# Joined attention-weight transposes, normalisation ahead of the sine products, and the last feed-forward block worked into the last attention stages

**Profiler page.** How to read it: one execution, slowest core, us unless ns; L and a number is a source line. 1 busy time by engine, 2 the same in 40 slices (tenths; PEclk the granted TensorE clock), 3 DMA queues, 4 the chain that set the end, 5 groups by cost and what they waited for, 6 DMA issues and landing times. The chain is left out here.

```text
span 1062.2 us, 16929 instructions
## 1 busy us (share of the span) xinstructions
PE 979.7 (92%) x4989; PEld 824.4 (78%) x4989; DVE 784.5 (74%) x1683; ACT 538.9 (51%) x1218; POOL 478.6 (45%) x468
## 2 busy tenths in 40 slices
PE   4688966799999999999999999999999999999986
PEld 3577645578888888888888878888888888888975
DVE  6779867677878686868787868787778777787535
ACT  4559843445454544454455444545545454545522
POOL 1723452655444463546353635463544354443304
PEclk9899996999999999999999999999999999999998
DMA  9328961211100111011000100110111010001032
GB/s 333 114 70 292 402 228 69 77 40 41 31 21 11 41 30 33 1 51 31 21 21 31 30 22 22 30 31 21 31 30 31 11 40 23 7 4 40 10 90 80
DMA packets 36503, 67.49 MB, mean 64 GB/s; under 512 B 4381, under 2 KB 5417, under 8 KB 36409
## 3 DMA queue, kind: packets, MB, share of 16 engines
q1 hardware_dynamic: 32400, 57.90, 16.8%
q0 software_dynamic: 1280, 4.20, 1.2%
q10 hardware_dynamic: 2728, 4.24, 1.1%
HBM read 52.16 MB, written 14.16 MB: 62 GB/s over the span
## 5 line engine op out<-in xcount | busy, mean ns | idle before, releaser
L1144 POOL TENSOR_TENSOR ropes<-ropes 128x512 f32<-128x512 f32 x80 | 104.5, 1306 | 232.8 <-DVE ropes L1304 232.8
L1219 ACT ACTIVATE pr<-PS,nmax 128x384 f32<-128x384 f32 x256 | 146.6, 580 | 120.7 <-DVE nmax L1319 120.6
L1231 ACT ACTIVATE pT_hi<-PS 128x512 fp32r<-128x512 f32 x192 | 107.1, 593 | 161.1 <-PE PS L1454 161.1
L1340 DVE TENSOR_TENSOR pT_lo<-PS,pT_hi 128x512 fp32r<-128x512 f32 x192 | 126.7, 688 | 56.4 <-ACT pT_hi L1231 54.9
L66 PE MATMUL PS<-xT_hi,wp_hi 128*128 128x512 f32 x384 | 151.4, 394 | 10.3 <-DVE ropes L1304 5.3
L68 PE MATMUL PS<-xT_hi,wp_lo 128*128 128x512 f32 x384 | 151.9, 396 | 0.0
L67 PE MATMUL PS<-xT_lo,wp_hi 128*128 128x512 f32 x384 | 151.9, 395 | 0.0
L1304 DVE TENSOR_TENSOR ropes<-PS,sin 64x512 f32<-64x512 f32 x160 | 110.2, 689 | 5.0
L1454 PE MATMUL PS<-ident,pr 128*128 128x128 f32 x768 | 106.1, 274 | 6.4 <-issue 5.3
L1454 PEld LDWEIGHTS PS<-ident,pr 128*128 128x128 f32 x768 | 88.5, 140 | 29.3 <-issue 18.0
L66 PE MATMUL PS<-wo_hi,oT_hi 128*128 128x512 f32 x256 | 105.6, 413 | 0.0
(11 more groups left out here) (253 smaller groups left out, 2195.0 us busy)
## 6 DMA issues: line engine op xcount, KB each, us to landing
raw<-in_attn_w SPq DMA_DIRECT2D x80, 256.0 KB, 2.7
raw<-in_expert_w SPq DMA_DIRECT2D x32, 256.0 KB, 6.0
x<-in_expert_w SPq DMA_DIRECT2D x28, 256.0 KB, 6.1
x<-in_x SPq DMA_DIRECT2D x16, 256.0 KB, 5.1
x_slots<-y ACTq DMA_DIRECT2D x1, 3840.0 KB, 12.2
xn<-x_slots SPq DMA_DIRECT2D x15, 256.0 KB, 6.2
expert_out<-y SPq DMA_DIRECT2D x15, 256.0 KB, 6.6
x_spill<-x SPq DMA_DIRECT2D x8, 256.0 KB, 2.0
```

Source lines behind the costliest of these rows:

```text
L1144: pool.tensor_tensor(full[m % 2][:, :], full[m % 2][:, :], rot[m % 2][:, :], ALU.add).then_inc(roped, 1)
L1219: act.activation(pr[par][:, h, :], PS[:, SC[h], 0:WIN], ACT.Exp, bias=nmax[par][:, h:h + 1], scale=-1.0, accum_out=rsum[par][:, h:h + 1]). ...
L1231: act.activation(pT[0][:, c, :], PS[:, bank, :], ACT.Copy).then_inc(pT_hi, 1)
L1340: dve.tensor_tensor(pT[1][:, c, :], PS[:, bank, :], f32(pT[0][:, c, :]), ALU.subtract).then_inc(pT_lo, 1)
```

**Old kernel.**

| what | value |
|---|---|
| median of 3 runs | 1064.1 us |
| profiled execution, its time | 1063.96 us |
| profiled execution, its span | 1062.2 us |
| PE busy | 979.7 us (92%), 4989 matmuls |
| DVE busy | 784.5 us (74%) |
| ACT busy | 538.9 us (51%) |
| POOL busy | 478.6 us (45%) |
| mean granted clock of TensorE | 0.981 of full |

**Computes.**

```python
xn = layernorm(x)
# attention: 32 query heads, 8 key/value heads, D = 128, rotary embedding
q = q * cos + rotate_half(q) * sin          # k likewise
scores = q @ k.T / sqrt(D)
scores = where(abs(i - j) < 128, -inf, scores)
s = concat(softmax(scores) @ v) @ Wo.T
# feed-forward: a base product and eight weighted low-rank products
base = xn @ W_base.T + b_base
gate = softmax(xn @ W_gate.T); thr = sigmoid(xn @ W_thr + b_thr) * 0.125
adapted = gate - thr
w = adapted * (adapted >= 0); w = w / sum(w)   # a sum of 0 counts as 1
moe = einsum('ner,ne,eor->no', xn @ A_w.T, w, B_w) * 2.0
x = x + s * silu(base + moe)
```

**Patch.** Block B: the three chunks of a stage's transposes are issued together, ahead of the output projection, in the order 2, 0, 1 and into three banks; the third is the score bank of head 2, whose next score product then waits for the low half of chunk 2. On VectorE the cosine product of the first rotary embedding of a stage stays ahead of the normalisation, and its two sine products move behind it. Block C is gone as a block. Its small products move four stages forward (one pair's last stage and the last pair's first), its gate arithmetic goes to the second stage of the last pair, with the sigmoid made from an exponential, and its base and low-rank products go where projections stood. The row products run on GpSimd for six row tiles and on VectorE for two; the bias and the tiles of x are loaded while attention still runs; the last output projection is done in two halves of 256 columns that are multiplied with the gate straight from PSUM. Functions that move nearly as they were (`gate_shift`, `adapt`) and ScalarE's order are left out below.

```diff
-        block_b(nc, A, sem, sb, PS, ident, xT, kept)
-        block_c(nc, A, sem, sb, PS, ident, xT, kept, x1_rows, x1_stored)
+        block_b(nc, A, sem, sb, PS, ident, xT, kept, x1_rows, x1_stored)
...
-        SC, TW, OB = (0, 1, 2, 0), 3, 7
-        WB0, KQ0, PT0, WD0, WF0 = RAW_SLOTS, 2, 2, NT, 1
+        SC, TW, OB = (0, 1, 2, 0), (3, 4, 2), 7
+        HT = (3, 4)
+        TURN_ORDER = (2, 0, 1)
+        WB0, KQ0, WD0, WF0 = RAW_SLOTS, 2, NT, 1
+        CHUNKS = TB - 1
...
-        FFN_SPLITS = {(2, 1): (0, 1), (2, 2): (2, 3), (3, 0): (4, 5), (3, 1): (6, 7), (3, 2): (8,)}
+        FFN_SPLITS = {(2, 0): (0, 1), (2, 1): (2, 3), (2, 2): (4, 5), (2, 3): (6, 7), (3, 0): (8,)}
+        LAST_PAIR = PP * TURNS - 1
+        LAST_STAGE = TB * (LAST_PAIR + 1) - 1
+        FFN_ORDER = (0, 1, 2, 3, NT - 1, 4, 5, 6)
+        HELD = FFN_ORDER.index(NT - 1)
+        ON_POOL = NT - 2
+        LAST_BANKS = (OB, SC[0])
...
+            sp.wait_ge(v_turned, LAST_PAIR + 1)
+            sp.dma_start(bias, A["base_b"].partition_broadcast(P).rearrange("p o n -> p (o n)")).then_inc(bias_in, 16)
+            sp.wait_ge(x1_stored, 16 * NT)
+            sp.wait_ge(sb_full, GQ * TB * LAST_PAIR)
+            for n in range(X1_SLOTS):
+                load_x1(n)
+            for n, t in enumerate(FFN_ORDER[:-1]):
+                sp.wait_ge(summed, n + 1)
+                if n != HELD:
+                    sp.dma_start(out_rows[t], attn[:, t, :]).then_inc(stored, 16)
+                if n + X1_SLOTS < NT:
+                    load_x1(n + X1_SLOTS)
+            for n, (t, cols) in enumerate(((NT - 1, slice(0, D // 2)), (FFN_ORDER[-1], slice(0, D)), (NT - 1, slice(D // 2, D)))):
+                sp.wait_ge(summed, NT + n)
+                sp.dma_start(out_rows[t][:, cols], attn[:, t, cols]).then_inc(stored, 16)
+            sp.wait_ge(stored, 16 * (NT + 1))
...
+            def hidden_rows():
+                pool.wait_ge(ad_ready, 1)
+                pool.wait_ge(wb_lo, WB0 + ATTN_TILES + 2 * KD)
+                for b in range(BATCH):
+                    rows = slice(TB * b, TB * (b + 1))
+                    pool.tensor_tensor(hw[:, rows, :].rearrange("p t (e r) -> p t e r", e=E1),
+                                       kept.small[:, rows, E1 + 1:].rearrange("p t (e r) -> p t e r", e=E1),
+                                       ad[:, rows, :].unsqueeze(3).broadcast_to([P, TB, E1, R1]), ALU.mult).then_inc(hw_ready, 1)
+            def gate_rows(n):
+                t = FFN_ORDER[n]
+                pool.wait_ge(g_ready, n + 1)
+                if TB <= t < NT - 1:
+                    pool.wait_ge(wo_done, WD0 + TB * LAST_PAIR + t - TB + 1)
+                pool.tensor_tensor(attn[:, t, :], attn[:, t, :], g[:, t, :], ALU.mult).then_inc(gated, 1)
...
+            def gate_exps():
+                act.wait_ge(shifted, 1)
+                act.activation(th[:, :], kept.small[:, :, E1], ACT.Exp, bias=ntb[:, 0:1], scale=-1.0).then_inc(ex_ready, 1)
+                act.activation(ex[:, :, :], ad[:, :, :], ACT.Exp).then_inc(ex_ready, 1)
+            def hidden_high(b):
+                act.wait_ge(hT_full, b + 1)
+                act.activation(hT[0][b][:, :], PS[:, HT[b], :], ACT.Copy).then_inc(hT_hi, 1)
+            def silu(n):
+                t = FFN_ORDER[n]
+                act.wait_ge(z_ready, n + 1)
+                act.activation(g[:, t, :], g[:, t, :], ACT.Silu).then_inc(g_ready, 1)
...
-            def rope(gg, pp, j):
+            def rope_cos(gg, pp, j):
                 m, p = (NPROJ - 1) * pp + j, PP * gg + pp
                 dve.wait_ge(proj_full, NPROJ * p + j + 1)
                 dve.wait_ge(kq_lo, KQ0 + kq_before(p, j))
                 dve.tensor_tensor(full[m % 2][:, :], PS[:, PJ + j % 2, :], cos[:, :], ALU.mult).then_inc(rope_read, 1)
+            def rope_sin(gg, pp, j):
+                m = (NPROJ - 1) * pp + j
...
+            def gate_shift():
+                dve.wait_ge(small_done, NT)
+                dve.wait_ge(tb_in, 16)
+                gl = kept.small[:, :, 0:E1]
+                step(dve.tensor_scalar(ntb[:, :], tbias[:, :], -1.0, None, ALU.mult), wait=False)
+                step(dve.tensor_reduce(m8[:, :], gl, AX.X, ALU.max))
+                dve.tensor_tensor(ad[:, :, :], gl, wide(m8), ALU.subtract).then_inc(shifted, 1)
...
+            def hidden_low(b):
+                dve.wait_ge(hT_hi, b + 1)
+                dve.tensor_tensor(hT[1][b][:, :], PS[:, HT[b], :], f32(hT[0][b][:, :]), ALU.subtract).then_inc(hT_lo, 1)
+            def add_bias(n):
+                t = FFN_ORDER[n]
+                dve.wait_ge(base_full, n + 1)
+                dve.wait_ge(bias_in, 16)
+                dve.tensor_tensor(g[:, t, :], PS[:, PJ + n % 2, :], bias, ALU.add).then_inc(z_ready, 1)
+            def add_x1(n):
+                t = FFN_ORDER[n]
+                if n < ON_POOL:
+                    dve.wait_ge(gated, n + 1)
+                else:
+                    dve.wait_ge(g_ready, n + 1)
+                    step(dve.tensor_tensor(attn[:, t, :], attn[:, t, :], g[:, t, :], ALU.mult))
+                dve.wait_ge(x1_in[n % X1_SLOTS], 16 * (n // X1_SLOTS + 1))
+                dve.tensor_tensor(attn[:, t, :], attn[:, t, :], x1[n % X1_SLOTS][:, :], ALU.add).then_inc(summed, 1)
+            def last_rows(half):
+                t, cols = NT - 1, slice(half * D // 2, (half + 1) * D // 2)
+                dve.wait_ge(wo_full, WF0 + LAST_STAGE + half + 1)
+                step(dve.tensor_tensor(scaled[:, cols], PS[:, LAST_BANKS[half], cols], g[:, t, cols], ALU.mult))
+                dve.wait_ge(summed, HELD + 1)
+                dve.tensor_tensor(attn[:, t, cols], attn[:, t, cols], scaled[:, cols], ALU.add).then_inc(summed, 1)
             def turn(gg, last):
                 for pp, i, stage_follows, pair_follows in stages(last):
+                    ending = in_last(pp, last)
                     ra, rb = ROPES[i] if pair_follows else (None, None)
                     if stage_follows:
                         maxima(gg, *following(pp, i), (0, 1, 2))
                         inverses(gg, *following(pp, i), 0)
+                    if ending and i == 1:
+                        gate_shift()
+                    if stage_follows:
                         maxima(gg, *following(pp, i), (3,))
                     if ra is not None:
-                        rope(gg, pp + 1, ra)
+                        rope_cos(gg, pp + 1, ra)
                     if stage_follows:
                         inverses(gg, *following(pp, i), 1)
                         norm_last(gg, *following(pp, i))
+                    if ra is not None:
+                        rope_sin(gg, pp + 1, ra)
+                    if ending and i == 2:
+                        for b in range(BATCH):
+                            hidden_low(b)
+                    if ending and i == TB - 1:
+                        add_bias(3)
+                        add_x1(0)
+                        add_bias(4)
+                        add_x1(1)
                     out_low(gg, pp, i)
                     if rb is not None:
-                        rope(gg, pp + 1, rb)
+                        rope_cos(gg, pp + 1, rb)
+                        rope_sin(gg, pp + 1, rb)
+                    if ending and i == 1:
+                        adapt()
+                    if ending and i == 2:
+                        add_bias(0)
+                        add_bias(1)
+                        add_bias(2)
                     if stage_follows:
                         turned_low(gg, *following(pp, i), (0, 1))
-                    accumulate(gg, pp, i)
+                    if not (ending and i == TB - 1):
+                        accumulate(gg, pp, i)
                     if stage_follows:
                         turned_low(gg, *following(pp, i), (2,))
                     if i == TB - 1 and pair_follows:
                         value_low(gg, pp + 1)
+                    if ending and i == TB - 1:
+                        add_x1(2)
+                        add_bias(5)
+                        add_x1(3)
+                        add_x1(4)
+                        add_bias(6)
+                        add_x1(5)
+                        add_bias(7)
+                        add_x1(6)
+                        last_rows(0)
+                        add_x1(7)
+                        last_rows(1)
...
+                    if SC[h] == TW[2] and not (isinstance(s, int) and s == 0):
+                        pe.wait_ge(pT_lo, CHUNKS * (s - 1) + 1)
...
+            def base(n):
+                t = FFN_ORDER[n]
+                pe.wait_ge(wb_lo, WB0 + ATTN_TILES + 2 * KD)
+                if n < 2:
+                    pe.wait_ge(small_done, NT - 1 + n)
+                else:
+                    pe.wait_ge(z_ready, n - 1)
+                for k in range(KD):
+                    mm3(pe, PS[:, PJ + n % 2, :], [x[:, k, t * P:(t + 1) * P] for x in xT],
```

(198 more changed lines are left out.)

166 lines of the change are left out of this document (26 added, 140 removed).

**Predicted.** The prediction took TensorE as the bound through the attention, so only time off its queue counts; savings of 5 + 6 + 7 = 18 us gave 1046 us, with a range of 1038 to 1055 us.

**Outcome.** Run time went down by 1.5%.

The kernel took 1048.01 us (median of 3 runs, 1045.88 to 1048.38) against 1064.1 us before: ratio 0.9845, 95% interval 0.9822 to 0.9868, or 16.5 us less by the ratio. The profiled execution was the fastest of the three: 1045.88 us with a span of 1044.1 us. The mean granted clock is 0.981 as before.

What follows compares the result with a forecast made beforehand.

Steps and rivals of the forecast that it cites:

- the joined transposes: Attention, TensorE: joining the group of four that stood alone removes 0.08 us in each of 63 stages, about 5 us.
- the normalisation ahead of the sine products: Stages with a rotary product: 1.4 us of VectorE leaves the transposes' path; about 32 stages recover 0.2 us each, some 6 us.
- the new end: Block C and the kernel's last stretch: less waiting and a shorter stretch after the last matmul, together 7 us.
- the rival: Attention: VectorE gets its work in a worse order, TensorE waits 0.4 us more in 64 stages, 1071 us; chance of slower 0.03.
- the price of a change between transposes and products: TensorE, after transposes: the first product starts 0.31 us ahead of the second, 0.08 us more than the usual 0.23 us.
- the bank shared with head 2: Attention: sharing should cost nothing, since the bank's low half is done some 2 us before the next score product.
- the tail behind it: Kernel's end: 11.4 us from the last matmul, over at 1050.75 us, to 1062.2 us; 6 us kept for last rows and store.
- the barrier and the gate's wait: Block C: 1.05 us idle at the barrier and TensorE's wait of about 2 us for the gate behind the bias load go.
- new waits: Last stages: the gate's chain and the hidden rows may bring back 1 to 2 us of waiting.

**Why the prediction came out right in its total, and not in its terms.**

The forecast was 1046 us with a range of 1038 to 1055 us; measured were 1048.01 us, against 1064.1 us before. It was the sum of three savings: 5 us for the joined transposes, 6 us for the normalisation ahead of the sine products, 7 us for the new end. That the total came so near is in part luck: the second saving was put too small, and the first rested on a price that isn't there.

**What bounds the kernel.** That TensorE's queue is the bound in the attention was right: a delay of 0.3 us in its queue, taken away, came out in the time in full. That is also why the rival, 0.4 us of new waiting in every stage and 1071 us, didn't come: in the repeating stages the transposes start 0.23 to 0.24 us after the last projection matmul, the pace of an undisturbed queue.

**The main cause, and the term that was too small.** The change is faster above all because VectorE's scaling of heads 2 and 3 no longer runs beside GpSimd's rotary sum. With the normalisation moved ahead of the sine products and nothing else, the kernel took 1054.44 us against 1064.94 us, ratio 0.9908 (0.9891 to 0.9924): some 10 of the 16 us. With the sine products put back ahead of it in the kernel after, and nothing else changed, the kernel took 1056.36 us where it had taken 1048.01 us: about 7 us by the ratios (0.9912 against 0.9845), 9.0 us by the traces. The forecast had the place and the sign of it, but put 0.2 us on each of 32 stages. The trace has 30 of them. In the first three of four turns of the loop (a turn is four pairs of key/value head and batch entry) 0.32 us was lost in each (0.55 for 0.23 us from one start to the next), in the last turn 0.19 us, and a group of transposes that started late lasts 0.06 us longer besides (1.09 for 1.03 us), in the last turn 0.03 us. For the first fourteen pairs, 28 such stages, that adds up to about 10.0 us, an estimate from these rows; the traces show 10.2 us there. In the middle of the attention a pair went from 50.68 to 49.92 us, 0.76 us for its two such stages.

**Its mechanism was incomplete.** The forecast took the 1.41 us of sine products ahead of the scaling for the delay. They are not enough to make it late. The scaling of the two heads itself was stretched from 0.75 to 1.69 us, because the sine products release GpSimd's sum of two SBUF tensors, which began at 529.13 us, 0.15 us before the scaling at 529.28 us. With GpSimd's sum held until the scaling was done, and VectorE's order left alone, the scaling took 0.75 us and the kernel 1054.33 us, the same gain. By the Trainium skill, page "SBUF — State Buffer", section "Who interferes with whom", GpSimd and a VectorE instruction in a two-port mode share a pair of ports that whoever issues first holds for its whole instruction, while the other is blocked; a scaling can run in such a mode. The trace agrees: the scaling that began at 529.28 us, behind the sum's start, took 1.36 us and so ended at 530.64 us, behind the sum, which ended at 530.42 us; one scaling of 384 columns takes 418 ns at the median and up to 1364 ns before, and 674 ns at most after.

**Joined transposes.** The step that failed is the price of a change between transposes and products, 0.08 us, forecast to be saved once in each of 63 stages. There is no such price. The 0.08 us by which the next product is late is part of the transposes' own time: eight cost 0.79 + 0.08 us, four 0.36 + 0.08 us, twelve 1.23 + 0.08 us, or 0.11 us each in every grouping. With the join alone a pair took 50.68 us, as before. The kernel with the join alone was nevertheless faster, by ratios of 0.9956 (0.9940 to 0.9973) and 0.9975 (0.9963 to 0.9987) in two measurements, 2.7 to 4.7 us. Up to the fifteenth pair the traces show 1.1 and 1.5 us of that: 0.7 us in the first pair, where the third chunk had waited 0.97 us for a bank, and 0.4 and 0.8 us at the two returns of the loop. The rest wasn't located. So the 5 us came near the measured size by luck, for a reason that doesn't exist. That the bank shared with head 2 costs nothing held roughly: with both attention changes a pair takes 50.0 to 50.1 us, with the order alone 49.92 us; whether the 0.1 us more is the bank's is not shown.

**The end.** Forecast 7 us. From the transposes of the values in the fifteenth of the sixteen pairs to the end of the span the kernel with both attention changes but the old end took 134.7 us (919.00 to 1053.7 us), the kernel after 126.5 us (917.57 to 1044.1 us): 8.2 us. That is no matter of one trace: in all six traces with the old end this stretch took 133.7 to 135.4 us, in the two with the new end 126.5 and 127.1 us. By the ratios, 0.9871 and 0.9845, it is about 3 us, with intervals that overlap; with the joined transposes and without the reordering it is 4.7 or 6.7 us (0.9956 or 0.9975 without the new end, 0.9912 with it). So the traces say 7 to 9 us, near the forecast, the ratios 3 to 7 us, and why they differ stays open. Two parts of the term were misread and made up for each other. The last matmul before was put at 1050.75 us, and the tail behind it at 11.4 us, to shrink to 6; it began at 1054.85 us, and the tail went from 7.35 to 4.6 us, a gain of 2.8 in place of 5.4 us. But TensorE's part shrank by 5.4 us in the first two traces of this part (919.00 to 1046.38 us, and 917.57 to 1039.54 us), more than the barrier and the gate's wait of 3 us less 1 to 2 us of new waits: the low-rank products' waits for VectorE, 0.66 and 1.00 us idle near 1052 and 1054 us, had been overlooked and went as well. The new waits came as forecast, 1.20 us ahead of the first low-rank product at 1008.33 us. What 1050.75 us marks is where the chain of work that ended last went over from TensorE to VectorE, which from there on set the time; in the kernel after, the chain does so 7.1 us before the end.

**What to carry to other kernels.**

When an engine's operation is late, compare its duration there with the same operation elsewhere in the trace before counting what stands ahead of it: here the same two scalings took 0.75 us alone and 1.69 us beside GpSimd, and moving either engine's work cured it. Take the price of a switch from groups of different sizes; a constant offset behind a group can be part of the group's own time. And where a chain leaves an engine is not where that engine stops; its timeline shows that.

**What the runs showed of the hardware.**

A scaling of 128x384 float32 elements by VectorE from SBUF to SBUF, started 0.15 us after a GpSimd sum of 128x512, ended only after that sum did: it took 1.36 us for 0.42 us, with the next one 1.69 us for 0.75 us, while GpSimd's sum kept its 1.29 us. VectorE's subtraction from PSUM, 0.69 us, ran beside the same kind of sum without delay (524.95 us and 525.01 us in the kernel after). Transposes of 128x128 float32 cost TensorE 0.11 us each at a granted clock of 1.00 of full, in groups of 4, 8 and 12. The stretch ahead of the attention, unchanged in all kernels, differed by up to 4.5 us between single executions (205.84 to 210.32 us), as much as the whole effect of the joined transposes.
